# Last sum before the mixer's last additions, and one combined product per half tile at the end of the graph stage

**Profiler page.** How to read it: one execution, slowest core, us unless ns; L and a number is a source line. 1 busy time by engine, 2 the same in 40 slices (tenths; PEclk the granted TensorE clock), 3 DMA queues, 4 the chain that set the end, 5 groups by cost and what they waited for, 6 DMA issues and landing times. The chain is left out here.

```text
span 1502.6 us, 28327 instructions
## 1 busy us (share of the span) xinstructions
PE 1226.2 (82%) x7815; PEld 1042.7 (69%) x7815; DVE 694.8 (46%) x1897; ACT 327.9 (22%) x941; POOL 715.9 (48%) x701
## 2 busy tenths in 40 slices
PE   3936996898989898982599999999585729999937
PEld 3724684686878686881299989899454618999934
DVE  5652475434242423256433323333476664656527
ACT  1620110111121212020233223333113213333310
POOL 1057677777777777301145555555300005656520
PEclk9977896898999998965599999999877559999965
DMA  5075234333333333120368898787340215222436
GB/s 131 2 244 165 74 88 152 102 96 101 103 102 104 101 103 104 56 65 22 101 220 276 252 319 260 259 280 239 115 129 22 68 33 178 69 95 70 125 108 177
DMA packets 125539, 199.45 MB, mean 133 GB/s; under 512 B 18640, under 2 KB 79978, under 8 KB 125471
## 3 DMA queue, kind: packets, MB, share of 16 engines
q1 hardware_dynamic: 88291, 108.65, 23.1%
q0 software_dynamic: 32400, 83.51, 18.9%
q10 hardware_dynamic: 4780, 6.43, 1.6%
HBM read 166.51 MB, written 37.03 MB: 135 GB/s over the span
## 5 line engine op out<-in xcount | busy, mean ns | idle before, releaser
L626 POOL DMA_INDIRECT graph_rows<-scaled_nodes,src_idx x391 | 399.7, 1022 | 139.9 <-issue 117.9
L990 PE MATMUL graph_psum<-graph_hot,graph_rows 128*128 128x128 f32 x1568 | 204.1, 294 | 13.7 <-DVE graph_hot L715 9.3
L990 PEld LDWEIGHTS graph_psum<-graph_hot,graph_rows 128*128 128x128 f32 x1568 | 199.7, 209 | 21.3 <-DVE graph_hot L715 11.6
L1531 PE MATMUL graph_experts_psum<-graph_experts_xT,graph_experts_w1s 128*128 128x128 f32 x1360 | 168.6, 278 | 4.9 <-DMA graph_experts_w1s<-in_gnn_w 4.9
L1531 PEld LDWEIGHTS graph_experts_psum<-graph_experts_xT,graph_experts_w1s 128*128 128x128 f32 x1360 | 160.8, 194 | 6.3 <-DVE graph_experts_xT L1449 5.0
L1541 PE MATMUL graph_experts_psum<-graph_experts_w2s,graph_experts_hidden 128*128 128x256 f32 x672 | 159.0, 379 | 0.0
L1499 ACT ACTIVATE graph_experts_hidden<-graph_experts_psum,graph_experts_b1T 128x128 f32<-128x128 f32 x340 | 97.2, 369 | 222.0 <-PE graph_experts_psum L1531 222.0
L1423 POOL DMA_INDIRECT graph_pairs<-graph_experts_y,graph_experts_y_idx x84 | 85.3, 1015 | 125.6 <-DVE graph_experts_x_idx L1453 89.3
L1415 POOL DMA_INDIRECT graph_experts_x<-graph_tokens,graph_experts_x_idx x90 | 91.1, 1013 | 82.5 <-DVE graph_experts_x_idx L1453 56.3
L1541 PEld LDWEIGHTS graph_experts_psum<-graph_experts_w2s,graph_experts_hidden 128*128 128x128 f32 x672 | 121.3, 190 | 13.2 <-issue 0.2
L729 DVE TENSOR_SCALAR graph_base_bc<-graph_base_bc 128x1 f32<-128x1 f32 x49 | 7.5, 154 | 264.5 <-PE graph_psum L990 253.3
(11 more groups left out here) (452 smaller groups left out, 1612.9 us busy)
## 6 DMA issues: line engine op xcount, KB each, us to landing
graph_experts_w1s<-in_gnn_w SPq DMA_DIRECT2D x64, 512.0 KB
graph_experts_w2s<-in_gnn_w SPq DMA_DIRECT2D x64, 512.0 KB
graph_rows<-scaled_nodes,src_idx POOLq DMA_INDIRECT x391
graph_pairs<-graph_blank SPq DMA_DIRECT2D x1, 5600.0 KB
dense_experts_w1s<-in_ffn_W SPq DMA_DIRECT2D x8, 512.0 KB
dense_experts_w2s<-in_ffn_W SPq DMA_DIRECT2D x8, 512.0 KB
graph_combine_y<-graph_pairs SPq DMA_DIRECT2D x13, 224.0 KB
dense_combine_y<-dense_pairs SPq DMA_DIRECT2D x13, 224.0 KB
```

What stands on the lines that cost most here:

```text
L626: nc.gpsimd.indirect_dma_start(out=rows[:, GC * n + c, :], out_offset=None, in_=a.h_dram[:, :], in_offset=bass.IndirectOffsetOnAxis(ap=a.s ...
L990: done = nc.tensor.matmul(seg[:, c * W:(c + 1) * W], rows[:, GC * (g % RING) + e, c * 128:(c + 1) * 128], hot[:, e, :], start=e == 0, stop ...
L1531: done = nc.tensor.matmul(up_ps[v][:, j * W * B:(j + 1) * W * B], w1s[:, n, c, j * 128:(j + 1) * 128], xT[:, v, c, :], start=c == 0, stop= ...
```

**Old kernel.**

| What | us |
|---|---|
| Time, median of 3 (1504.49 to 1509.18) | 1508.32 |
| Profiled execution, its own time | 1504.28 |
| Its span | 1502.6 |
| TensorE busy | 1226.2 |
| VectorE busy | 694.8 |
| ScalarE busy | 327.9 |
| Tiles of tokens and logits: first TensorE instruction | 647.41 |
| Last token copy of ScalarE begins | 679.37 |
| VectorE's last instruction of the stage begins | 681.55 |
| Routing stage: first VectorE instruction | 685.43 |

**Reference program.**

```python
h = feats * rsqrt(deg_out)[:, None]
m = segment_sum(h[src], dst) * rsqrt(deg_in)[:, None]
x = (m @ W_gc + b_gc) + (feats @ W_res + b_res)     # tokens
logits = x @ Wg + bg
vals, idx = top_k(logits, 2)
gates = softmax(vals)
...
x = x + graph(xn) + mixer(xn)
x = x + dense_experts(layernorm(x))
```

**Patch.** VectorE does segment 48 before `add_mix(4)`, and TensorE waits for its additions to `accT` alone (`last_added`). For each half of a tile, one product with `turn_wg`, 192 columns wide (identity beside the gate weights of that half), gives 128 token columns and 64 columns of logits. The logits of the two halves are no longer summed by TensorE: ScalarE copies both, scaled, to SBUF in a second instruction of 128 columns a tile, and VectorE adds the halves and the bias for five tiles at a time. Five PSUM banks are used in turn, not four. GpSimd places the two identities in the first stage.

```diff
-                for to, what in ((a.wo, d["mix_Wo"]), (a.w_res, d["gnn_W_res"]), (a.wg, d["gnn_Wg"])):
+                for to, what in ((a.wo, d["mix_Wo"]), (a.w_res, d["gnn_W_res"])):
...
+                load(a.turn_wg[:, 128:128 + DC * E_GNN].rearrange("p (c n) -> p c n", c=DC), d["gnn_Wg"].rearrange("(c p) n -> p c n", p=128), s["rest_in"])
...
+                for at in (0, 128 + DC * E_GNN):
+                    nc.gpsimd.tensor_copy(a.turn_wg[:, at:at + 128], r.ident[:])
...
-        token_ps = [k.banks[n][0:T, 0:D] for n in (1, 2, 7, 3)]
-        logit_ps = [k.banks[n][0:T, 0:E_GNN] for n in (0, 4, 5, 6)]
+        tile_ps = [k.banks[n][0:T, :] for n in (1, 0, 2, 7, 3)]
+        token_cols = lambda tile: tile.rearrange("p (c n) -> p c n", c=DC)[:, :, 0:128]
+        parts = rows[0:T].rearrange("p s d -> p (s d)")[:, 0:NT * DC * E_GNN].rearrange("p (i c n) -> p i c n", c=DC, n=E_GNN)
...
+                        added = nc.vector.tensor_tensor(at_base, at_base, seg.rearrange("p (c w) -> p c w", c=DC), ALU.add)
+                        if g + 1 == EG:
+                            added.then_inc(s["last_added"], 1)
...
-                    for u in range(U):
-                        i = U * g + u
-                        dve.wait_ge(s["tile_turned"], i + 1)
-                        nc.vector.scalar_tensor_tensor(q.logits[:, i, :], logit_ps[i % 4], rs_in[:, i:i + 1], a.bg_bc[:],
-                                                       ALU.mult, ALU.add).then_inc(s["logits_kept"], 1)
-                    dve.wait_ge(s["logits_kept"], U * g + U)
+                    dve.wait_ge(s["parts_kept"], U * g + U)
+                    nc.vector.tensor_tensor(q.logits[:, at, :], parts[:, at, 0, :], parts[:, at, 1, :], ALU.add).then_inc(s["parts_added"], 1)
+                    dve.wait_ge(s["parts_added"], g + 1)
+                    nc.vector.tensor_tensor(q.logits[:, at, :], q.logits[:, at, :], a.bg_bc[:].unsqueeze(1).broadcast_to([T, U, E_GNN]),
+                                            ALU.add).then_inc(s["logits_kept"], 1)
+                    dve.wait_ge(s["logits_kept"], g + 1)
...
+                    if g == NG - 1:
+                        segment(EG - 1)
                     add_mix(g)
-                segment(EG - 1)
-                added_so_far()
-                dve.sem_inc(s["all_added"], 1)
...
-                act.wait_ge(s["all_added"], 1)
                 for i in range(NT):
                     act.wait_ge(s["tile_turned"], i + 1)
-                    nc.scalar.activation(r.nodes[:, i, :], token_ps[i % 4], ACT.Copy, scale=rs_in[:, i:i + 1]).then_inc(s["xg_kept"], 1)
+                    nc.scalar.activation(r.nodes[:, i, :].rearrange("p (c n) -> p c n", c=DC), token_cols(tile_ps[i % 5]),
+                                         ACT.Copy, scale=rs_in[:, i:i + 1]).then_inc(s["xg_kept"], 1)
+                    nc.scalar.activation(parts[:, i], tile_ps[i % 5][:, 128:128 + DC * E_GNN].rearrange("p (c n) -> p c n", c=DC),
+                                         ACT.Copy, scale=rs_in[:, i:i + 1]).then_inc(s["parts_kept"], 1)
...
-                    for c in range(DC):
-                        nc.tensor.transpose(token_ps[i % 4][:, c * 128:(c + 1) * 128], a.accT[:, c, i * T:(i + 1) * T], r.ident[:])
-                    for c in range(DC):
-                        done = nc.tensor.matmul(logit_ps[i % 4], a.accT[:, c, i * T:(i + 1) * T], a.wg[:, c, :], start=c == 0, stop=c == DC - 1)
+                    for c in range(DC):
+                        done = nc.tensor.matmul(tile_ps[i % 5][:, c * wide_by:(c + 1) * wide_by], a.accT[:, c, i * T:(i + 1) * T],
+                                                a.turn_wg[:, c * wide_by:(c + 1) * wide_by], start=True, stop=True)
                     done.then_inc(s["tile_turned"], 1)
...
-                segment(EG - 1)
-                pe.wait_ge(s["all_added"], 1)
+                units = segment(EG - 1)
+                pe.wait_ge(s["last_added"], units)
```

**Outcome.** Faster: a run takes 1.5% less time than it did.

The changed kernel takes 1484.26 us, median of four runs (1479.43 to 1487.08), beside 1507.62 us for the kernel before: a ratio of 0.9848, 95% interval 0.9833 to 0.9862, 23.4 us between the medians. The profiled execution took 1485.03 us, its span is 1483.3 us.

A forecast was written before the change was run, and what follows sets the result against it. The prediction took one chain at the graph stage's end as the bound: VectorE's addition, then TensorE's 25 tiles. Gains of 3.3 us (earlier start) and 11.6 us (tiles) made 14.9 us, 1.0%: 1493.5 us, between 1488 and 1502.

The forecast's parts named there:

- The earlier start: End of the graph stage: with the last segment ahead, the first tile comes at about 644.1 us, a gain of 3.3 us.
- The clock: TensorE's granted clock in the 25 tiles: 1.00 before the gap, 0.50 in the tiles, expected to survive the shorter gap.
- The tile loop: The 25 tiles ending the graph stage: 20.4 us with the first tile instead of 32.0, a gain of 11.6 us.
- then ScalarE sets the pace: ScalarE's copies in the tiles: 0.47 us for 256 columns plus about 0.31 for 128, 0.78 us a tile, 19.5 us.
- The part of the products: TensorE in the tiles: four 192-column passes replace six weight loads, 0.70 us a tile instead of 1.28, at full clock.
- The way to no gain: In the tiles: clock falls to 0.50, 1.40 us a tile, 35 us in all, about 1508 us; within 0.3% had chance 0.10.

**Why the prediction was right in its direction and wrong in its size.**

**The main cause.** The gain is TensorE's clock in the 25 tiles: 1.00 granted instead of 0.50, which cuts the loop from first tile to last token copy from 31.96 to 16.55 us. Besides, the tiles begin 3.5 us earlier after the last sum; the tail behind them is unchanged (6.07 us against 6.06). The kernel before, the changed kernel and four runs between them show it (the loop is from the first tile to the last token copy, the path from the start of the last sum to the routing stage; the kernels with an early sum were timed twice):

| Last sum, TensorE's idle before the tiles | Passes a tile | Granted clock in the tiles | Loop, us | Path, us | Ratio to the kernel before |
|---|---|---|---|---|---|
| late, 4.25 us (before) | six | 0.50 | 31.96 | 46.01 | 1 |
| early, 0.72 us (changed) | four wide | 1.00 | 16.55 | 27.08 | 0.9848, 0.9868 |
| early, 0.72 us | six | 1.00 | 16.62 | 27.16 | 0.9883, 0.9863 |
| late, 2.87 us | four wide | falls, 1.00 again after 3.5 us | 18.23 | 30.92 | 0.9900 |
| late, 4.25 us | four wide | 0.50, 1.00 again after 6 us | 19.53 | 33.58 | 0.9918 |
| late, 2.87 us | six | falls to 0.50 and stays | 31.38 | 44.07 | 0.9999 |

So either part of the change wins more than half of the gain: the order keeps the clock up, the wide products bring it back when it has fallen. The clock is read from one traced execution of each kernel, and from two of the kernels with an early sum.

**The earlier start** was put at 3.3 us. It measured 3.5 us (4.46 us from the start of the last sum to the first tile, against 7.99).

**The clock** was expected to survive the shorter gap. It did: TensorE idled 0.72 us and the clock read 1.00 before and after. That condition of the forecast held.

**The tile loop** is the term that was mis-sized: 20.4 us predicted, 16.55 measured. The failed step is "then ScalarE sets the pace", at 0.47 + 0.31 = 0.78 us a tile. The two ScalarE copies do last 0.47 and 0.36 us in the rows, but the second starts 0.38 us after the first, and the next first 0.27 us after that: they overlap, and a pair takes 0.65 us. That is TensorE's pace, 16.52 / 25 = 0.66 us a tile, and ScalarE keeps up with it: its last token copy starts at 658.20, right behind TensorE's last product (641.65 + 16.52 = 658.17), so no copies had queued up. How fast ScalarE could go isn't shown. Summed durations were taken for a pace. The trace of the kernel before could have told, in the timeline of ScalarE in its first stage:

```profile
78.03 0.47 ACT L406 ACTIVATE prepare_h_out<-prepare_psum,prepare_rs_out 125x256 f32<-125x256 f32 x1 [0.43 <-PE prepare_psum L461]
78.41 0.22 ACT L407 ACTIVATE graph_logits<-prepare_psum 125x64 f32<-125x64 f32 x1
```

Here too the second instruction starts 0.38 us after one of 0.47 us. The sum also set unlike ends side by side: its 20.4 us are 25 whole pairs and 0.9 us of first tile, while the 32.0 us before end where the last copy starts. With 24 pairs of 0.65 us and the same 0.9 the loop is 16.5 us and the gain 3.3 + 15.5 = 18.8 us, a time near 1490 us from the 1508.3 that the prediction started from. So this step and the earlier start explain some 4 of the 8.5 us by which the measured 23.4 exceeds the 14.9 that were forecast; the other 4.5 us were not found on the path (last paragraph of this part).

**The part of the products** is a second step that failed. The loop was said to shrink because four passes replace six weight loads. The halving came from the clock alone: at 1.00, six passes take 16.62 us for 25 tiles and four wide ones 16.55, and at 0.50 six take 31.96 / 25 = 1.28 us a tile and four wide ones 1.33. What the wide products can do is restore a fallen clock, which the prediction did not see; behind the short gap there was nothing to restore.

**The way to no gain** was a clock fallen to 0.50 and 1.40 us a tile throughout. The price was about right (19 wide passes in 6.33 us at 0.50 are 1.33 us for four), but the condition does not last: in the two runs where the clock was down under the wide products, it was back about 3.5 and 6 us after the first of them, and the kernel still gained 13 us.

The Trainium skill says in "TensorE: Matmul & The Clock Gate", Part 1, that the throttled state is the default and that activity releases it. The traces with wide products after a fall agree (1.00 again after 3.5 and 6 us). The run with a late sum and six passes shows no release: in two stretches of 10 us, each with 10.00 us busy in the rows, the clock stayed at 0.50.

**What lies beyond** the 18.9 us on the path isn't settled. The medians differed by 23.4 us in the first comparison, whose interval (0.9833 to 0.9862) leaves out 18.9 us (0.9875), and by 21.1 when the unchanged kernels were timed again. In the first trace the changed kernel was already 2.1 us ahead at its first gather (90.7 us against 92.8), where the change has hardly acted; six other traces of kernels with the same first stage had that gather at 91.4 to 93.2. One of these is a second trace of the changed kernel itself: the gather at 92.8, as in the kernel before, and the path 27.09 us again. From the routing stage to the end the first trace lost 1.9 us again (1483.3 - 664.27 = 819.0, against 1502.6 - 685.43 = 817.2). Such spread between executions can make the rest, but no run shows that it does.

**What to carry to other kernels.**

Where a short stage follows a wait of TensorE, read the granted clock on both sides of it before counting passes: here the order that shortened the wait cut the stage from 31.96 to 16.62 us with the old passes. If the wait can't be shortened, the kind of pass can matter: here products of 192 columns brought the clock back where transposes and products of 64 columns left it at 0.50. Once the clock was held, they brought nothing that shows. Take an engine's pace from the starts of consecutive rows, not from the sum of their durations.

**What was not expected of the hardware.**

The same six passes ran 16.6 us at 1.00 after an idle of 0.72 us, and 31 us at 0.50, but for their start, after one of 2.87 us: what came before decided, in both cases with rows that show TensorE busy throughout. After the 2.87 us the tiles even began at 1.00, and the clock fell only while TensorE was at work again (0.76 in the stretch from 647.0 to 647.5 us, with TensorE busy since 646.61). Whether the transposes or the products of 64 columns leave the clock low wasn't tried apart.
